# Four places in place of two for the normalised chunks of an attention and mixture-of-experts kernel

## The chip, the cores and the metric

The kernel runs on one core of one Trainium2 chip. The metric is the device time of one execution in microseconds (us). A core has TensorE (PE, matrix products, with its weight loads PEld), VectorE (DVE), ScalarE (ACT), GpSimd (POOL) and SyncE (SP, which issues DMA transfers here). They run their own instruction streams in order and meet at semaphores.

## The reference, cut to what matters

`x` is 64 x 64 tokens of width 128, that is 4096 rows. One layer of cross attention and one mixture-of-experts layer follow:

```python
x = x + xattn(layernorm(x), ctx, ctx, mask, Wq, Wk, Wv, Wo)      # 16 heads of width 8
h = layernorm(x) * ln_g + ln_b
logits = h @ Wr                                                   # 7 routed experts, top 2
gates = softmax(top2(logits))
routed = scatter_add(gates * ((silu(xe @ W1) * (xe @ W3)) @ W2))  # xe: the rows of each expert, capacity 366
shared = (silu(h @ W1s) * (h @ W3s)) @ W2s                        # F = 512
out = x + routed + shared
```

## The kernel before, in words

The 4096 tokens are 32 tiles of 128 rows (`NT` = 32). A pipeline of steps i = -2 to 35 (`pipeline`, L312) does the attention: in step i TensorE scores tile i, weighs the values of tile i-2, turns the probabilities of tile i-1, projects out tile i-4 and turns the attention output of tile i-3. The last four steps (32 to 35) have no tile to score and drain the pipeline. In each step ScalarE copies q and k, then `copy_att` (L786, the turned attention output that TensorE's `project_out`, L616, waits for), the values and `copy_probs`, and makes the exponentials. VectorE adds the attention to `x_sb` (`add_residual`) and takes each tile's statistics.

The rest works on chunks of four tiles (`CH` = 4, `NC` = 8 chunks). GpSimd turns the statistics into `rstd` and `shift` (`token_scale`, L465): tiles 0 to 23 in steps 28 and 29, and the last eight tiles (`SPLIT` = 24 on) after the pipeline, when the statistics of tile 31 are there. That counts the semaphore `t_scaled` to 1 and then to 2. A chunk is then normalised by `normalise_chunk`, four instructions of one tile each, on GpSimd (L445: chunks 0, 1, 3, 5, 7) or on ScalarE (L833: chunks 2, 4, 6). The result goes into `t_sb`, which has two places, chunk c into place c % 2. Two users read it: SyncE stores it to the array `normed` in HBM (L358 to L364), from which the experts' rows are gathered much later, and TensorE transposes it (`to_hidden`, L638). `await_chunk` (L298) makes the writer wait until both have done with the chunk that was in the place before, and for chunks 6 and 7 until `t_scaled` is 2, as they hold tiles 24 to 31.

VectorE scales the transposed chunk by `ln_g` and `ln_b` into `h_t` (`scale_chunk`, L1026), and TensorE computes the router's logits of it (`route`, L650).

The shared part is 8 units (one for a chunk) of four slots (`up`, L682: six matmuls of 512 columns; then `silu_slot` on ScalarE, L869; then `gate_slot` on VectorE, L1174; and `down` of the unit before, L704). The operands of `up` are split into a high and a low part: ScalarE makes the high part (`split_unit`, L853, and `split_weights`), GpSimd the low one (`lower_unit`, L453, and `lower_shared`, L499, for the shared weights); of unit 0 VectorE makes the low part. Slot f waits for the gating of slot f-2. The first five slots also carry the hidden work: slot 0 carries the transposes of chunks 2 and 3, and slots 1, 2, 3 and 4 those of chunks 4, 5, 6 and 7 (`CHUNKS_OF_SLOT`, L265). Slot 4 is slot 0 of unit 1, and it waits for the gating of slot 2.

The orders around the change, each written out by hand:

- GpSimd: chunk 0 in step 30, chunk 1 in step 31, `lower_shared`, chunk 3, `token_scale` of the last eight tiles, chunk 5, `lower_unit(1)`, chunk 7.
- ScalarE: step 32 (`copy_att(28)`, `copy_probs(31)`), `split_unit(0)` ahead of step 33, then after step 35 chunk 2, silu of slot 0, chunk 4, silu of slot 1, `split_unit(1)`, chunk 6, silu of slots 2 and 3.

`shared_room` (L121) has three parts of 1024 columns. The attention uses the first two (`shifted`, `probs`), and the gathered rows `xe` (L179) come to lie over all three after the chunks are stored.

Of the kernel before, what the change touches and what calls it, by code (L numbers as in the profile page):

```python
# [13 lines left out]
ACT = mybir.ActivationFunctionType  # L14
# [31 lines left out]
def xattn_moe(nc, x, turned, mask, w_by_in, ln_g, ln_b, wr, w1, w3, w2, w1s, w3s, w2s, normed, out):  # L46
# [24 lines left out]
    with ExitStack() as stack:  # L71
# [54 lines left out]
        att_inv = sb("att_inv", [P, H])  # L126
        att = sb("att", [P, 2, H, HD])
        att_t = sb("att_t", [P, P])
        t_sb = sb("t_sb", [P, 2, CH, D])
        h_t = sb("h_t", [P, NT * P])  # L130
        logits = sb("logits", [P, NT, E])

# [90 lines left out]
        att_projected = sem("att_projected")  # L223
        x1_ready = sem("x1_ready")
        stats_ready = sem("stats_ready")
        t_ready = [sem("t_ready0"), sem("t_ready1")]
        t_stored = [sem("t_stored0"), sem("t_stored1")]
        t_transposed = sem("t_transposed")
        h_ready = sem("h_ready")
        routed = sem("routed")  # L230
# [63 lines left out]
        def unit_part(n, part):  # L294

            return unit_parts[:, n % 2, part, 0:unit_width(n)]

        def await_chunk(engine, c):  # L298

            engine.wait_ge(t_scaled, 1 if (c + 1) * CH <= SPLIT else 2)  # L300
            at_least(engine, t_transposed, c - 1)
            at_least(engine, t_stored[c % 2], c // 2 * 16)

        block = stack.enter_context(nc.Block())

# [17 lines left out]
        @block.sync  # L323
        def _(sp):
            sp.dma_start(w_t[:, :, :], w_by_in).then_inc(w_loaded, 16)
            sp.dma_start(xc_t[:, 0, :, :], turned[:, 0, :, :]).then_inc(turned_loaded[0], 16)
            sp.dma_start(mask_rows[:, :, :], mask).then_inc(mask_loaded, 16)
            sp.dma_start(x_sb[:, 0:GROUP, :], x_tiles[:, 0:GROUP, :]).then_inc(x_loaded[0], 16)
            sp.dma_start(xc_t[:, 1, :, :], turned[:, 1, :, :]).then_inc(turned_loaded[1], 16)
            sp.dma_start(x_sb[:, GROUP:2 * GROUP, :], x_tiles[:, GROUP:2 * GROUP, :]).then_inc(x_loaded[1], 16)  # L330
            for n in range(2, RING):
                sp.dma_start(xc_t[:, n, :, :], turned[:, n, :, :]).then_inc(turned_loaded[n], 16)
            for n in range(2, 4):
                of = slice((n - 1) * NT // 4 if n == 3 else 2 * GROUP, NT // 2 if n == 2 else NT)
                sp.dma_start(x_sb[:, of, :], x_tiles[:, of, :]).then_inc(x_loaded[n], 16)
            sp.dma_start(g_col[:, :], ln_g.rearrange("(p a) -> p a", a=1)).then_inc(small_loaded, 16)
            sp.dma_start(b_col[:, :], ln_b.rearrange("(p a) -> p a", a=1)).then_inc(small_loaded, 16)
            sp.dma_start(wr_sb[:, :], wr).then_inc(small_loaded, 16)
            sp.dma_start(w1_sb[:, E, :], w1s).then_inc(shared_loaded, 16)
            sp.dma_start(w3_sb[:, E, :], w3s).then_inc(shared_loaded, 16)  # L340
            sp.dma_start(w2_sb[:, E, :, :], w2s.rearrange("(f p) d -> p f d", p=P)).then_inc(shared_loaded, 16)

            def load_expert(e, part):
                if part == 0:
                    sp.dma_start(w1_sb[:, e, :], w1[e, :, :]).then_inc(experts_loaded, 16)
                elif part == 1:
                    sp.dma_start(w3_sb[:, e, :], w3[e, :, :]).then_inc(experts_loaded, 16)
                else:
                    sp.dma_start(w2_sb[:, e, :, :], w2[e, :, :].rearrange("(f p) d -> p f d", p=P))\
                      .then_inc(experts_loaded, 16)  # L350

            for n in range(RING, NT):

                sp.wait_ge(projected, n - RING + 1)
                sp.dma_start(xc_t[:, n % RING, :, :], turned[:, n, :, :]).then_inc(turned_loaded[n % RING], 16)
                if n >= FIRST_WEIGHT and n - FIRST_WEIGHT < 3 * E:
                    load_expert((n - FIRST_WEIGHT) // 3, (n - FIRST_WEIGHT) % 3)
            with sp.Fori(0, NC // 2, 1) as pair:  # L358
                n = pair * 2
                for par in range(2):  # L360

                    sp.wait_ge(t_ready[par], pair + 1)
                    sp.dma_start(normed_tiles[:, bass.ds((n + par) * CH, CH), :], t_sb[:, par, :, :])\
                      .then_inc(t_stored[par], 16)  # L364
            sp.wait_ge(zero_ready, 1)
            sp.dma_start(out[T:T + P, :], zero_rows[:, :]).then_inc(out_stored, 16)
            with sp.Fori(0, NC, 1) as c:
                sp.wait_ge(summed, c + 1)
                sp.dma_start(out_tiles[:, bass.ds(c * CH, CH), :], x_sb[:, bass.ds(c * CH, CH), :]).then_inc(out_stored, 16)
            sp.wait_ge(scattered, 16 * EB * E)  # L370
# [3 lines left out]
        def _(pool):  # L374
# [70 lines left out]
            def normalise_chunk(c):  # L445

                await_chunk(pool, c)
                for t in range(c * CH, (c + 1) * CH):
                    ins = pool.tensor_scalar(t_sb[:, c % 2, t % CH, :], x_sb[:, t, :], rstd[:, t:t + 1],
                                             shift[:, t:t + 1], ALU.mult, ALU.add)  # L450
                ins.then_inc(t_ready[c % 2], 1)

            def lower_unit(n):  # L453

# [49 lines left out]

            pool.wait_ge(mask_ready, 1)
            pipeline(pool, step, {0: later_consts})
            lower_shared()
            normalise_chunk(3)
            for part in range(4):
                token_scale(SPLIT, NT, part)  # L510
            normalise_chunk(5)
            lower_unit(1)
            normalise_chunk(7)
            for n in range(2, NC):
# [1 line left out]


            pool.wait_ge(table_ready, 1)
            for par in range(2):
                pool.wait_ge(t_stored[par], 16 * (NC // 2))  # L520

            def gather(e):
                for k in range(EB):
# [21 lines left out]
        def _(pe):  # L545
# [90 lines left out]


            def to_hidden(c):  # L638
                pe.wait_ge(t_ready[c % 2], c // 2 + 1)
                if c < 2:  # L640
                    pe.wait_ge(shift_ready, NT)
                elif c == 3:
                    pe.wait_ge(x1_ready, NT)
                else:
                    pe.wait_ge(h_ready, c - 1)
                for k in range(CH):
                    ins = pe.transpose(hidden_bank(c)[:, k * P:(k + 1) * P], t_sb[:, c % 2, k, :], ident[:, :])
                ins.then_inc(t_transposed, 1)

            def route(c):  # L650
# [131 lines left out]
        def _(act):  # L782
# [50 lines left out]
            def normalise_chunk(c):  # L833

                await_chunk(act, c)
                for t in range(c * CH, (c + 1) * CH):
                    ins = act.activation(t_sb[:, c % 2, t % CH, :], x_sb[:, t, :], ACT.Identity,
                                         scale=rstd[:, t:t + 1], bias=shift[:, t:t + 1])
                ins.then_inc(t_ready[c % 2], 1)

            def split_weights(m):

# [20 lines left out]
                split_unit(0)  # L863


            pipeline(act, step, {NT - 3: lambda: split_weights(0), NT + 1: start_unit})
            normalise_chunk(2)

            def silu_slot(n, f):  # L869
                width = unit_width(n)  # L870
# [4 lines left out]

            for f in range(FB):
                silu_slot(0, f)
                if f == 0:
                    normalise_chunk(4)
                if f == 1:  # L880
                    split_unit(1)
                    normalise_chunk(6)
# [428 lines left out]
```

## Time and profile before

| | us |
|---|---|
| median of 3 runs | 320.66 |
| lowest and highest of them | 319.22, 322.18 |
| the profiled execution's own time | 319.04 |
| its span, first to last instruction | 317.2 |

Busy shares of the span are PE 87%, DVE 70%, ACT 48% and POOL 47%, and TensorE's mean granted clock is 0.973 of full speed (2.4 GHz). The attention pipeline fills the span up to about 150 us, the shared part runs from there to about 247 us, the experts follow, and from about 290 us the last scatters end the program. Times in the trace are microseconds from the span's start, and all windows below are in these. Where a timeline row merges several instructions (x4), its second number is the time from the start of the first to the end of the last. The idle time in brackets is what the engine waited just before the row, with what released it.

### The profile page before, as it was taken

Reading aid. Unit: us, or ns where it says so; the run is one execution under the profiler, and the core shown is the slowest. Engines: PE = TensorE matmul, PEld = TensorE weight load, DVE = VectorE, ACT = ScalarE, POOL = GpSimd, SP = SyncE. Lnnn points to the kernel's source line nnn. Section 1 sums busy time; section 2 is a strip of 40 time slices with the busy share of each in tenths; the row PEclk is TensorE's granted clock in tenths of the full one; section 3 lists DMA queues with packets and bytes.
Section 4 is the critical chain, followed back from the end, with each engine's and each line's share of the span. In section 5 each row is a group of like instructions: output and inputs, shape, how many; then the busy total and the mean of one; then the engine's idle time right before and its main releaser. Section 6 shows DMA issues by size and latency. Waiting matters only on the chain.

```text
span 317.2 us, 11937 instructions
## 1 busy us (share of the span) xinstructions
PE 275.9 (87%) x4969; PEld 235.4 (74%) x4969; DVE 222.2 (70%) x497; ACT 153.5 (48%) x301; POOL 149.4 (47%) x311
## 2 busy tenths in 40 slices
PE   3799989999999898967879998999999999999700
PEld 2577777778787677856658887888889999999700
DVE  4869978999999878895556769965447676667200
ACT  3268756777777776863742362212224445443100
POOL 6445444454555444792661101101037778555664
PEclk9999999999999999997999999999999999999965
DMA  6831333333333320020331101110102332332322
GB/s 197 247 93 37 104 103 103 95 110 102 106 103 105 99 75 4 4 71 2 85 90 39 36 0 33 35 33 0 35 1 84 85 85 41 28 33 25 27 26 25
DMA packets 26822, 20.66 MB, mean 65 GB/s; under 512 B 2496, under 2 KB 23744, under 8 KB 26768
## 3 DMA queue, kind: packets, MB, share of 16 engines
q1 hardware_dynamic: 23072, 17.14, 18.5%
q0 software_dynamic: 3696, 2.76, 6.6%
q8 instruction: 40, 0.66, 0.9%
q14 instruction: 14, 0.11, 0.1%
HBM read 14.25 MB, written 5.64 MB: 63 GB/s over the span
## 4 chain that ended last, share of the span: by engine, by line
PE 61%; DVE 12%; DMA 10%; issue 9%; POOL 4%; ACT 3%; POOLq 1%; SPq 0%; DVEq 0%; ACTq 0%
PE turned_probs L589 10%; PE turned_probs L718 8%; PE bank L604 7%; DMA out_rows<-ye,to_row 6%; PE scores L581 5%; PE scores L699 4%; PE scores L701 4%; PE scores L700 4%; PE bank L676 4%; PE scores L575 4%; POOL out_rows L538 4%; PE bank L559 4%; PE bank L620 2%; DMA normed<-t_sb 2%; PE bank L555 2%
## 5 line engine op out<-in xcount | busy, mean ns | idle before, releaser
L873 ACT ACTIVATE silu<-scores 128x512 f32<-128x512 f32 (+1 forms) x60 | 32.3, 540 | 85.3 <-PE scores L701 81.3
L1178 DVE TENSOR_TENSOR gated<-silu,scores 128x512 f32<-128x512 f32 (+1 forms) x60 | 36.9, 616 | 35.1 <-ACT silu L873 32.2
L462 POOL TENSOR_TENSOR k_masked<-qk,slot_mask 128x512 f32<-128x512 f32 x32 | 33.3, 1041 | 53.0 <-issue 37.3
L699 PE MATMUL scores<-unit_parts,w_high 128*128 128x512 f32 (+1 forms) x120 | 48.7, 406 | 2.1 <-DVE gated L1178 1.2
L793 ACT ACTIVATE probs_t<-turned_probs 128x1024 f32<-128x1024 f32 x32 | 32.8, 1024 | 35.0 <-PE turned_probs L589 34.9
L961 DVE TENSOR_REDUCE row_max<-scores 128x16 f32<-128x1024 f32 x32 | 39.2, 1224 | 13.8 <-PE scores L581 13.4
L718 PEld LDWEIGHTS turned_probs<-w_sb,gated 128*128 128x128 f32 x352 | 45.4, 191 | 3.6 <-DVE gated L1178 1.5
L718 PE MATMUL turned_probs<-w_sb,gated 128*128 128x128 f32 x352 | 46.6, 275 | 0.4 <-DVE gated L1178 0.4
L701 PE MATMUL scores<-unit_parts,w_low 128*128 128x512 f32 (+1 forms) x120 | 43.6, 363 | 0.0
L700 PE MATMUL scores<-unit_parts,w_high 128*128 128x512 f32 (+1 forms) x120 | 43.5, 362 | 0.0
L538 POOL DMA_INDIRECT out_rows<-ye,to_row x21 | 32.7, 1557 | 16.8 <-DMA out_rows<-ye,to_row 12.2
L967 DVE TENSOR_TENSOR shared_room<-scores,row_max 128x1024 f32<-128x1024 f32 x32 | 39.2, 1225 | 1.1
L806 ACT ACTIVATE shared_room<-shared_room,exp_scale 128x1024 f32<-128x1024 f32 x32 | 36.5, 1142 | 4.6 <-DVE shared_room L967 4.6
L589 PE MATMUL turned_probs<-ident,shared_room 128*128 128x128 f32 x256 | 36.6, 287 | 1.2 <-issue 1.2
L456 POOL TENSOR_TENSOR unit_parts<-h_t,unit_parts 128x512 fp32r<-128x512 f32 x7 | 9.2, 1311 | 58.2 <-ACT unit_parts L860 58.2
L604 PEld LDWEIGHTS bank<-v_block,probs_t 128*32 128x32 f32 x2048 | 21.7, 111 | 17.3 <-issue 16.7
L589 PEld LDWEIGHTS turned_probs<-ident,shared_room 128*128 128x128 f32 x256 | 28.6, 145 | 3.1 <-issue 1.4
L604 PE MATMUL bank<-v_block,probs_t 128*32 128x18 f32 x2048 | 25.2, 187 | 4.3 <-DVE att L986 2.2
L699 PEld LDWEIGHTS scores<-unit_parts,w_high 128*128 128x128 f32 x120 | 22.8, 190 | 5.3 <-issue 3.1
L525 POOL DMA_INDIRECT shared_room<-normed,from_row x21 | 21.2, 1012 | 11.4 <-issue 6.1
L701 PEld LDWEIGHTS scores<-unit_parts,w_low 128*128 128x128 f32 x120 | 22.6, 188 | 2.8
L700 PEld LDWEIGHTS scores<-unit_parts,w_high 128*128 128x128 f32 x120 | 22.9, 190 | 1.4
(180 smaller groups left out, 479.1 us busy)
## 6 DMA issues: line engine op xcount, KB each, us to landing
w_sb<-in_w SPq DMA_DIRECT2D x21, 256.0 KB, 2.8
xc_t<-in_turned SPq DMA_DIRECT2D x32, 128.0 KB, 2.1
normed<-t_sb SPq DMA_DIRECT2D x8, 256.0 KB, 2.8
out_rows<-x_sb SPq DMA_DIRECT2D x8, 256.0 KB, 2.3
x_sb<-in_x SPq DMA_DIRECT2D x2, 256.0 KB, 3.8
x_sb<-in_x SPq DMA_DIRECT2D x1, 512.0 KB, 5.4
shared_room<-normed,from_row POOLq DMA_INDIRECT x21, 2.7
out_rows<-ye,to_row POOLq DMA_INDIRECT x21, 3.3
```

The lines of the kernel that those rows point to most:

```text
L462: pool.tensor_tensor(k_masked[:, par, :, :], qk[:, par, 1, :].unsqueeze(1).to_broadcast([P, J, P]), slot_mask[:, :].unsqueeze(2).to_broadc ...
L538: pool.indirect_dma_start(out, bass.IndirectOffsetOnAxis(ap=to_row[:, s:s + 1].bitcast(U32), axis=0), ye[:, e % 2, k, :], None, compute_op ...
L589: ins = pe.transpose(turned_probs[:, c // 4, c % 4 * P:(c % 4 + 1) * P], probs[:, c * P:(c + 1) * P], ident[:, :])
L604: ins = pe.matmul(bank[6][rows, pair * W:(pair + 1) * W], probs_t[:, pair, rows], v_block[:, slot, quarter // 2, pair, :, :].rearrange("p ...
L699: pe.matmul(into, w_high[:, m % 2, k, columns], high, start=True, stop=False)
L700: pe.matmul(into, w_high[:, m % 2, k, columns], low, start=False, stop=False)
L701: ins = pe.matmul(into, w_low[:, m % 2, k, columns], high, start=False, stop=True)
L718: ins = pe.matmul(down_bank(n, k), gated[:, n % 2, f, k * P:(k + 1) * P], w2_sb[:, e, f, :], start=(f == 0), stop=(f == FB - 1))
L806: act.activation(probs[:, :], shifted[:, :, :].rearrange("p h k -> p (h k)"), ACT.Exp, scale=exp_scale[:, bass.ds(n, 1)]).then_inc(exp_rea ...
L961: dve.tensor_reduce(row_max[:, :].rearrange("p (g j) -> p g j", j=J), logits_of_rows, X, ALU.max)\
L967: dve.tensor_tensor(shifted[:, :, :].rearrange("p (g j) k -> p g j k", j=J), logits_of_rows, row_max[:, :].rearrange("p (g j) -> p g j", j ...
L1178: dve.tensor_tensor(gated[:, n % 2, f, 0:width], silu[:, f % 2, 0:width], bank[2 * (f % 2) + 1][:, 0:width], ALU.mult).then_inc(gated_read ...
```

## The change

`t_sb` with its two places goes, and four places take its place (`TR` = 4), chunk c in place c % 4: places 0 and 1 are the new tensor `t_low`, places 2 and 3 are the third part of `shared_room`. Semaphores, waits and stores follow: a writer waits for the transposes of chunk c-4 instead of c-2, and for the store of chunk c-4. SyncE's loop of two iterations of a pair is written out as eight stores. In GpSimd's order chunk 3 moves ahead of `lower_shared` and chunk 5 ahead of the second `token_scale`. In ScalarE's order chunk 2 moves from behind step 35 to ahead of step 32, and chunk 4 from between the silus of slots 0 and 1 to behind step 35.

```diff
-        t_sb = sb("t_sb", [P, 2, CH, D])
+        TR = 4
+        t_low = sb("t_low", [P, 2, CH, D])
+        t_high = shared_room[:, 2 * H * S:3 * H * S].rearrange("p (a c d) -> p a c d", a=2, c=CH)
...
+        def t_rows(c):
+            return (t_low if c % TR < 2 else t_high)[:, c % 2, :, :]
+
         def await_chunk(engine, c):
 
             engine.wait_ge(t_scaled, 1 if (c + 1) * CH <= SPLIT else 2)
-            at_least(engine, t_transposed, c - 1)
-            at_least(engine, t_stored[c % 2], c // 2 * 16)
+            at_least(engine, t_transposed, c - TR + 1)
+            at_least(engine, t_stored[c % TR], c // TR * 16)
...
-            with sp.Fori(0, NC // 2, 1) as pair:
-                n = pair * 2
-                for par in range(2):
-
-                    sp.wait_ge(t_ready[par], pair + 1)
-                    sp.dma_start(normed_tiles[:, bass.ds((n + par) * CH, CH), :], t_sb[:, par, :, :])\
-                      .then_inc(t_stored[par], 16)
+            for c in range(NC):
+                sp.wait_ge(t_ready[c % TR], c // TR + 1)
+                sp.dma_start(normed_tiles[:, c * CH:(c + 1) * CH, :], t_rows(c)).then_inc(t_stored[c % TR], 16)
...
             pipeline(pool, step, {0: later_consts})
+            normalise_chunk(3)
             lower_shared()
-            normalise_chunk(3)
+            normalise_chunk(5)
             for part in range(4):
                 token_scale(SPLIT, NT, part)
-            normalise_chunk(5)
             lower_unit(1)
             normalise_chunk(7)
...
-            for par in range(2):
-                pool.wait_ge(t_stored[par], 16 * (NC // 2))
+            for n in range(TR):
+                pool.wait_ge(t_stored[n], 16 * (NC // TR))
...
-            pipeline(act, step, {NT - 3: lambda: split_weights(0), NT + 1: start_unit})
-            normalise_chunk(2)
+            pipeline(act, step, {NT - 3: lambda: split_weights(0), NT: lambda: normalise_chunk(2), NT + 1: start_unit})
+            normalise_chunk(4)
...
             for f in range(FB):
                 silu_slot(0, f)
-                if f == 0:
-                    normalise_chunk(4)
                 if f == 1:
                     split_unit(1)
                     normalise_chunk(6)
```

## Rows read from the trace of the kernel before

**Rows 1.** The page's first part: busy us (share of the span) x instructions.
```profile
PE 275.9 (87%) x4969; PEld 235.4 (74%) x4969; DVE 222.2 (70%) x497; ACT 153.5 (48%) x301; POOL 149.4 (47%) x311
```

**Rows 2.** Windows: stretch, length, busy us (instructions) by engine, PEclk, DMA share, GB/s.
```profile
144.60:146.30 1.70, 1.53 (x8) 1.12 (x6) 1.11 (x6) 1.02 (x1) 0.00 (x0) 0.50 0.00 0
...
150.30:153.80 3.50, 3.43 (x79) 2.89 (x80) 2.42 (x7) 3.47 (x7) 1.86 (x7) 1.00 0.21 59
153.80:157.10 3.30, 2.07 (x41) 1.44 (x39) 1.89 (x5) 1.73 (x6) 2.33 (x12) 1.00 0.36 102
157.10:160.70 3.60, 2.42 (x42) 1.79 (x42) 1.59 (x3) 0.98 (x2) 3.11 (x12) 1.00 0.29 77
160.70:164.20 3.50, 3.02 (x47) 2.25 (x47) 1.66 (x4) 2.62 (x6) 1.88 (x3) 1.00 0.33 97
...
200.00:236.00 36.00, 36.00 (x213) 30.84 (x212) 22.18 (x47) 7.99 (x14) 3.91 (x3) 1.00 0.07 23
```

**Rows 3.** Chain of waits, 150 to 165 us: start, us on the chain, what.
```profile
150.31 1.65 ACT t_sb L837 x4
...
152.16 3.16 DMA normed<-t_sb
...
157.28 3.80 DMA normed<-t_sb
...
163.35 0.70 DVE gated L1178
...
164.19 0.47 PE scores L699
```

**Rows 4.** Timeline of ScalarE, 139 to 165 us: start, us, instruction [idle before <- releaser].
```profile
141.27 1.15 ACT L806 ACTIVATE shared_room<-shared_room,exp_scale 128x1024 f32<-128x1024 f32 x1 [0.21 <-DVE shared_room L967]
142.32 0.26 ACT L788 ACTIVATE att_t<-bank 128x128 f32<-128x128 f32 x1
144.67 1.02 ACT L793 ACTIVATE probs_t<-turned_probs 128x1024 f32<-128x1024 f32 x1 [2.09 <-PE turned_probs L589]
...
151.97 1.28 ACT L873 ACT_TABLE_LOAD   x1
...
155.43 1.65 ACT L837 ACTIVATE t_sb<-x_sb,shift,rstd 128x128 f32<-128x128 f32 x4 [1.57 <-DMA normed<-t_sb]
...
161.18 1.65 ACT L837 ACTIVATE t_sb<-x_sb,shift,rstd 128x128 f32<-128x128 f32 x4 [3.10 <-DMA normed<-t_sb]
```

**Rows 5.** Timeline of GpSimd, 134 to 172 us.
```profile
136.85 3.47 POOL L449 TENSOR_SCALAR t_sb<-x_sb,rstd,shift 128x128 f32<-128x128 f32 x8
140.29 2.52 POOL L502 TENSOR_TENSOR w_low<-w_sb,w_high 128x512 fp32r<-128x512 f32 x2
149.13 2.27 POOL L449 TENSOR_SCALAR t_sb<-x_sb,rstd,shift 128x128 f32<-128x128 f32 x4 [6.33 <-PE scores L647]
152.94 0.21 POOL L469 TENSOR_TENSOR variance<-stats_all 128x8 f32<-128x8 f32 x1 [1.53 <-DVE stats_all L997]
...
158.70 0.24 POOL L486 TENSOR_SCALAR shift<-shift 128x8 f32<-128x8 f32 x1
...
160.63 1.29 POOL L456 TENSOR_TENSOR unit_parts<-h_t,unit_parts 128x512 fp32r<-128x512 f32 x1
```

**Rows 6.** Timeline of TensorE and its weight loads, 139 to 165 us.
```profile
142.31 0.73 PE L604 MATMUL bank<-v_block,probs_t 128*32 128x18 f32 x64 [1.98 <-DVE att L986]
...
144.21 0.55 PEld L620 LDWEIGHTS bank<-w_t,att_t 128*128 128x128 f32 x2
...
157.13 0.66 PE L647 MATMUL turned_probs<-ident,t_sb 128*128 128x128 f32 x4 [1.26 <-ACT t_sb L837]
...
160.73 0.66 PE L647 MATMUL bank<-ident,t_sb 128*128 128x128 f32 x4 [1.18 <-POOL t_sb L449]
```

**Rows 7.** VectorE's instruction on line 986: one of its timeline, and the group's summary.
```profile
137.46 0.35 DVE L986 SCALAR_TENSOR_TENSOR att<-bank,row_any,att_inv 128x128 f32<-128x128 f32 x1
...
L986 DVE SCALAR_TENSOR_TENSOR att<-bank,row_any,att_inv x32: 350/351/352, 24.1 to 149.1; 128x128 f32<-128x128 f32 x32
```

More of the change, by code:

```diff
@@ L225, in xattn_moe @@
         stats_ready = sem("stats_ready")
-        t_ready = [sem("t_ready0"), sem("t_ready1")]
-        t_stored = [sem("t_stored0"), sem("t_stored1")]
+        t_ready = [sem(f"t_ready{n}") for n in range(TR)]
+        t_stored = [sem(f"t_stored{n}") for n in range(TR)]
         t_transposed = sem("t_transposed")
@@ L448, in normalise_chunk @@
                 for t in range(c * CH, (c + 1) * CH):
-                    ins = pool.tensor_scalar(t_sb[:, c % 2, t % CH, :], x_sb[:, t, :], rstd[:, t:t + 1],
+                    ins = pool.tensor_scalar(t_rows(c)[:, t % CH, :], x_sb[:, t, :], rstd[:, t:t + 1],
                                              shift[:, t:t + 1], ALU.mult, ALU.add)
-                ins.then_inc(t_ready[c % 2], 1)
+                ins.then_inc(t_ready[c % TR], 1)
             def lower_unit(n):
@@ L638, in to_hidden @@
             def to_hidden(c):
-                pe.wait_ge(t_ready[c % 2], c // 2 + 1)
+                pe.wait_ge(t_ready[c % TR], c // TR + 1)
                 if c < 2:
@@ L646, in to_hidden @@
                 for k in range(CH):
-                    ins = pe.transpose(hidden_bank(c)[:, k * P:(k + 1) * P], t_sb[:, c % 2, k, :], ident[:, :])
+                    ins = pe.transpose(hidden_bank(c)[:, k * P:(k + 1) * P], t_rows(c)[:, k, :], ident[:, :])
                 ins.then_inc(t_transposed, 1)
@@ L836, in normalise_chunk @@
                 for t in range(c * CH, (c + 1) * CH):
-                    ins = act.activation(t_sb[:, c % 2, t % CH, :], x_sb[:, t, :], ACT.Identity,
+                    ins = act.activation(t_rows(c)[:, t % CH, :], x_sb[:, t, :], ACT.Identity,
                                          scale=rstd[:, t:t + 1], bias=shift[:, t:t + 1])
-                ins.then_inc(t_ready[c % 2], 1)
+                ins.then_inc(t_ready[c % TR], 1)
             def split_weights(m):
```

## The prediction

> **What bounds the kernel now.** I began with the page's shares: TensorE is busy for 87% of the span [rows 1], so a change pays where TensorE waits. The table by windows shows such a place in the first slots of the shared part: from 153.8 to 164.2 us TensorE is busy for 2.07, 2.42 and 3.02 of 3.30, 3.60 and 3.50 us [rows 2], so 2.89 us of 10.4 are idle, at a granted clock of 1.00 (2.4 GHz). The chain of waits says what holds it: ScalarE normalises chunk 2 (150.31), its store takes 3.16 us, ScalarE normalises chunk 4 into the same place (155.43), that store takes 3.80 us, then chunk 6, and silu and gating of slot 2 lead to TensorE's slot 4 at 164.19 [rows 3]. ScalarE's timeline has the same two waits as idle time, 1.57 ahead of chunk 4 and 3.10 ahead of chunk 6 [rows 4]. So two places tie even chunks to each other by a DMA's landing. TensorE sees it three times: 1.26 us ahead of chunk 4's transposes, 1.18 ahead of chunk 5's (GpSimd makes that chunk only after its second `token_scale`) [rows 6], and ahead of slot 4.
>
> **The change, part by part.** I carry each stream forward from the last point where nothing moves.
>
> ScalarE, chunk 2 ahead of step 32. Its inputs are ready long before (the first 24 tiles are scaled before chunk 0 starts at 136.85 [rows 5]) and it waits for no place. It follows the last exponential, so it starts where `copy_att(28)` starts now, at 142.32 [rows 4], and pushes that copy back by four tiles. Four tiles take 1.65 us, and an instruction starts about 0.1 before its forerunner's end (141.27 + 1.15 against 142.32 [rows 4]), so the copy starts at 143.9 and ends at about 144.15. TensorE loads the copied weights at 144.21 [rows 6], behind the transposes of tile 31, and ScalarE's next work is at 144.67 [rows 4]. So the move is worth between nothing and about 0.1 us of delay, and as this is on the path that ends in TensorE's slot 0 I take 0.05. If that cover were thinner, everything behind it would slip: `project_out(28)`, VectorE's sums, chunk 0's transposes.
>
> ScalarE, chunk 4 behind step 35. It needs chunk 0's place, which is stored before step 32, and takes exactly the slot that chunk 2 has now, 150.31 to 151.96 [rows 3]. The table load for silu (1.28 us at 151.97 [rows 4]) and silu of slot 0 stay where they are.
>
> GpSimd, chunk 3 ahead of `lower_shared`. Eight tiles take 3.47 us [rows 5], so a chunk takes 1.74: chunk 3 runs from 140.29 to 142.03 and `lower_shared` (2.52 us) ends at 144.55 instead of 142.81. TensorE first needs it in slot 0, after 150.3: hidden, with some 5 us of cover.
>
> GpSimd, chunk 5 ahead of `token_scale`. It needs the transposes of chunk 1, which is the wait that now releases chunk 3 at 149.13 [rows 5]. So it takes that slot, 149.13 to 151.40, and `token_scale` still starts with the last statistics at 152.94 and ends at 158.94 [rows 5]. The cover is 1.5 us of idle time; without it `token_scale` would slip one for one.
>
> What these do to the slots. TensorE's slots 0 and 1 run as now. When it has routed chunk 2, chunk 4 is ready, so the transposes at 157.13 start the idle 1.26 earlier, at 155.87 [rows 6]. Between these and chunk 5's now lie 160.73 - 1.18 - 157.13 = 2.42 us of its own work [rows 6], so those start at 158.3 and find chunk 5 ready. Another slot of about 2.4 us leads to chunk 6's transposes at 160.7 and to the door of slot 4 at 161.1.
>
> **What is late next.** Chunk 6 holds tiles 24 to 27 and still waits for `token_scale`, 158.70 + 0.24 = 158.94 [rows 5]; with about 0.05 for the signal ScalarE starts it at 159.0 instead of 161.18 [rows 4]. Silu of slot 2 is queued behind it on ScalarE, and slot 4 behind that silu's gating. From the start of chunk 6 to slot 4 now is 164.19 - 161.18 = 3.01 us [rows 3, 4], so slot 4 starts at 162.0. TensorE is there at 161.1 and waits 0.9. `lower_unit(1)` (1.29 us [rows 5]) then follows `token_scale` directly and ends at 160.2, in time for slot 4; chunk 7 ends at 162.0, and its transposes come later.
>
> Gain at slot 4: 164.19 - 162.0 = 2.18 us. Less 0.05 for the late copy that is 2.1. Behind slot 4 I find nothing with a time of its own: TensorE is busy for 36.00 of 36.00 us from 200 to 236 [rows 2], the expert weights are long there, the gathers wait for a table made of these logits. So 2.1 us should reach the end.
>
> The rest. The eight written-out stores take SyncE's loop away, and nobody waits for SyncE; stores in the order of chunks still find their chunks in that order. The two more waits ahead of the gathers are for stores that landed 70 us before: 0, at most 0.1.
>
> Chunk 3 beside VectorE. Just after 141 VectorE's short instructions for tile 30 are on the chain, and GpSimd would scale tiles beside them instead of subtracting weights. VectorE's L986 took 0.35 at 137.46, beside the eight tiles of chunks 0 and 1, and 350 to 352 ns in all 32 cases [rows 5, 7]. I take 0; the bound from above is one GpSimd tile, 0.43 us. Below nothing is excluded, as GpSimd already works there now. The Trainium skill, SBUF — State Buffer, "Who interferes with whom", says that a VectorE instruction with two SBUF inputs and a GpSimd one that reads SBUF block each other fully, the later one waiting out the whole of the other. Were L986, with its two small operands in SBUF, such a case, the sum would be 1.7 in place of 2.1; the row at 137.46 speaks against it. GpSimd's 2.27 us for the chunk at 149.13, against 1.74 elsewhere, fits the rule, and chunk 5 inherits it with its cover.
>
> **Sum.** 319.04 - 2.1 = 316.9 us for a profiled execution. That execution is 1.6 us below the median of the three runs, so for the median I subtract from 320.66: 318.5, or 0.66% less. The median itself may sit anywhere in the runs' spread (319.22 to 322.18), and the profiled one pulls a little down; I say 318.4.
>
> **The rivals.**
>
> *A part is lost.* Half a microsecond to 1.6 of the gain goes: `copy_att(28)` is later than I lay out (its slack is 0.06 us), VectorE is held by a GpSimd tile (0.43), or VectorE's order (`scale_chunk(4)` ahead of gating slot 1) holds TensorE's slot 3. For it speaks the thin slack; against it the 0.9 us that TensorE has over at slot 4, which cover anything in the slots themselves. Gain 0.5 to 1.6, median near 319.6. Chance 0.18.
>
> *No gain.* The releasers of the waits are inferred; if chunks 4 and 6 waited for something else than the stores, or if the time comes back later (VectorE's routing work between 172 and 197), the time stays at 320.7. Against it: chunk 6's other conditions, chunk 4's transposes (157.8) and `token_scale` (158.94), were met 2.2 us before it started. Chance 0.05.
>
> *Slower, by TensorE's clock.* The clock is at 0.50 (1.2 GHz) from 144.6 to 146.3 [rows 2], after TensorE had idled 1.98 us up to 142.31 [rows 6]. The place is `copy_att(28)`: if ScalarE has to load a table for chunk 2's function behind the exponential (1.28 us [rows 4]), the copy ends at 145.4, TensorE idles another 1.2 us at the low clock, and may go into the slots without having risen. The busy 3.43 and 2.07 us of the next windows [rows 2] would take twice as long, +5.5; with 1.2 for the wait and -2.1 that gives +4.6, or 325. It becomes a loss once more than 2.1 us are lost, that is when the lower clock lasts over some 0.9 us of full-speed work beyond that wait. Against it: the same function now runs at 150.31 after that same exponential with no load between, the only load is the one for silu, and the slack argument gives a wait near zero. Chance 0.06.
>
> *Forecast as laid out.* Gain 1.6 to 2.4. Chance 0.71.
>
> **How the numbers follow.** A measurement of this kernel can tell about 1% (3.2 us) from no change. The forecast is inside that band, and a median 1.1 us luckier than 318.4 passes it; out of 0.71 I give 0.14 to that, and 0.02 to faster for a gain that I overlook. The rival with a part lost and the one without gain are within 1%, but for 0.01 each way. So faster 0.17, within 1% 0.76, slower 0.07. The range: the gain's ends 0.5 and 2.4 with a spread of medians of about 1 us give 316.4 to 321.0.
>
> **What would show it.** In the profile after: no idle time with the store as its releaser ahead of chunks 4 and 6; chunk 2 at 142.3 and no table load by it; `copy_att(28)` at 143.9 and TensorE's load of it at 144.2 to 144.3; transposes of chunk 4 at 155.9 and of chunk 5 at 158.3, without idle time before them; chunk 6 starting right after GpSimd's L486 near 159.0; and slot 4 of TensorE near 162.0 and waiting for the gating. I would be wrong if the copy slips by more than 0.3 us, if the granted clock after 148 us is under 1.00, if `token_scale` ends later than 159.1, or if the shift at slot 4 is not found again at the first gather of the experts' rows.

## The result, and the profile after

| | runs | median us | lowest to highest |
|---|---|---|---|
| before | 13 | 319.79 | 317.90 to 322.66 |
| changed | 13 | 317.90 | 315.88 to 322.80 |

The ratio is 0.9937, with a 95% interval of 0.9908 to 0.9966: about 2.0 us less, between 1.1 and 2.9. A second series of the changed kernel gave 0.9947 (0.9915 to 0.9979). The forecast was 318.4 us and 2.1 us less. The ratio leaves out the three runs of the changed kernel that lie more than 1.5% above its fastest (320.97, 321.85 and 322.80 us); in the second series no run lies so far out.

The profiled execution of the changed kernel was the longest of its 13, at 322.80 us. The page has its span, and the two lines that matter of its second part (each digit is a fortieth of the span):

```profile
span 320.9 us, 11907 instructions
...
PE   3698789998998989996999998999999999999700
...
PEclk9999999999999999997799999999999999999965
```

Its last attention exponential starts at 145.57 us, 4.3 later than in the trace before (141.27, [rows 4]), although nothing ahead of it is changed; over all the traces below that point lies between 139.7 and 145.9. So I count every trace from there. The trace's TensorE clock is the second difference: the two 7 in PEclk are stretches partly at 1.2 GHz. I took a second trace of the same kernel (after_again), which has its clock at full speed throughout this part. Its ScalarE timeline, whose last exponential starts at 143.74:

```profile
144.79 1.64 ACT L838 ACTIVATE shared_room<-x_sb,shift,rstd 128x128 f32<-128x128 f32 x4
146.34 0.26 ACT L789 ACTIVATE att_t<-bank 128x128 f32<-128x128 f32 x1
...
152.32 1.64 ACT L838 ACTIVATE t_low<-x_sb,shift,rstd 128x128 f32<-128x128 f32 x4
153.97 1.28 ACT L874 ACT_TABLE_LOAD   x1
...
161.01 1.65 ACT L838 ACTIVATE shared_room<-x_sb,shift,rstd 128x128 f32<-128x128 f32 x4 [2.37 <-POOL shift L487]
```

These are chunks 2, 4 and 6, the copy behind chunk 2, and silu's table load. The two idle times with a store as their releaser [rows 4] are gone; chunk 6 waits for GpSimd's `shift`. No load comes with chunk 2. GpSimd in the same trace:

```profile
151.14 2.28 POOL L450 TENSOR_SCALAR t_low<-x_sb,rstd,shift 128x128 f32<-128x128 f32 x4 [4.11 <-issue]
154.94 0.21 POOL L470 TENSOR_TENSOR variance<-stats_all 128x8 f32<-128x8 f32 x1 [1.52 <-DVE stats_all L996]
...
160.74 0.24 POOL L487 TENSOR_SCALAR shift<-shift 128x8 f32<-128x8 f32 x1
160.94 1.29 POOL L457 TENSOR_TENSOR unit_parts<-h_t,unit_parts 128x512 fp32r<-128x512 f32 x1
```

Chunk 5 sits where chunk 3 was [rows 5], `token_scale` starts 1.5 us behind it, and chunk 6 starts 0.03 us after the end of `shift`. TensorE, with the output weights of `project_out(28)`, the transposes of chunks 0, 4, 5 and 6, and slot 4:

```profile
146.64 0.49 PE L621 MATMUL bank<-w_t,att_t 128*128 128x128 f32 x2
...
147.08 0.60 PE L648 MATMUL scores<-ident,t_low 128*128 128x128 f32 x4
...
157.78 0.66 PE L648 MATMUL turned_probs<-ident,t_low 128*128 128x128 f32 x4
...
160.13 0.66 PE L648 MATMUL bank<-ident,t_low 128*128 128x128 f32 x4
...
162.72 0.66 PE L648 MATMUL turned_probs<-ident,shared_room 128*128 128x128 f32 x4 [0.16 <-ACT shared_room L838]
...
164.01 0.47 PE L700 MATMUL scores<-unit_parts,w_high 128*128 128x512 f32 x1 [0.64 <-DVE gated L1177]
```

The waits of 1.26 and 1.18 us [rows 6] are gone. What is left in this stretch is 0.16 and 0.64.

### The profile page after: what moved, and what is told of

It reads as the page before. It is cut to its first block, busy times and chain, and to the rows that moved or that the text cites. A ratio compares the mean times of both kernels' runs of the same rounds, so it can differ in the third digit from the quotient of the medians.

```text
span 320.9 us, 11907 instructions
## 1 busy us (share of the span) xinstructions
PE 276.9 (86%) x4969; PEld 236.6 (74%) x4969; DVE 222.4 (69%) x497; ACT 153.5 (48%) x301; POOL 149.5 (47%) x311
## 4 chain that ended last, share of the span: by engine, by line
PE 61%; DVE 12%; issue 10%; DMA 7%; POOL 5%; ACT 2%; POOLq 1%; SPq 0%; DVEq 0%; ACTq 0%
PE turned_probs L590 10%; PE turned_probs L719 8%; PE bank L605 6%; DMA out_rows<-ye,to_row 6%; PE scores L582 5%; PE scores L700 5%; PE scores L701 4%; PE scores L702 4%; PE bank L677 4%; POOL out_rows L539 4%; PE scores L576 4%; PE bank L560 3%; PE bank L621 2%; PE bank L556 2%; PE bank L557 2%
## 5 line engine op out<-in xcount | busy, mean ns | idle before, releaser
L700 PE MATMUL scores<-unit_parts,w_high 128*128 128x512 f32 (+1 forms) x120 | 49.3, 411 | 2.3 <-DVE gated L1177 1.4
L701 PE MATMUL scores<-unit_parts,w_high 128*128 128x512 f32 (+1 forms) x120 | 44.0, 366 | 0.0
```

The lines of the kernel that those rows point to most:

```text
L700: pe.matmul(into, w_high[:, m % 2, k, columns], high, start=True, stop=False)
L701: pe.matmul(into, w_high[:, m % 2, k, columns], low, start=False, stop=False)
```

## The experiments

Two measures serve in all of them: the start of chunk 0's transposes and the start of slot 4, both from the start of the last exponential (us), with what remains of the span behind that exponential. "Clock" says where TensorE was at 1.2 GHz between these points.

| trace | chunk 0 | slot 4 | rest of span | clock |
|---|---|---|---|---|
| before | 3.80 | 22.92 | 175.93 | low in the drain |
| before_again | 2.97 | 22.91 | 176.52 | low in slot 0 |
| before_fill | 3.39 | 21.86 | 175.11 | full |
| changed, first trace | 4.11 | 22.21 | 175.33 | low in the drain and slot 0 |
| after_again | 3.34 | 20.27 | 173.26 | full |
| places_only | 2.97 | 23.68 | 177.77 | low in slots 0, 3 |
| scalar_moves | 3.34 | 23.13 | 176.46 | low in slot 3 |
| gpsimd_moves | 2.98 | 19.90 | 173.06 | full |
| behind_copy | 2.98 | 19.88 | 172.88 | full |
| silu_first | 3.33 | 19.35 | 172.94 | full |
| both_orders | 2.98 | 19.00 | 172.57 | full |
| late_copy | 5.24 | 23.10 | 176.02 | low up to slot 0 |
| fill_clock | 3.34 | 20.28 | 173.98 | full |
| both_filled | 3.38 | 19.42 | 172.55 | full |

My theory: the changed kernel gains at slot 4 what the stores and the late chunk 5 had cost, down to the end of `token_scale`. The rivals are those of the prediction, and one that the first trace brought up: that the moved chunk 2 calls the low clock each time.

**after_again**: the changed kernel, no edit.

> The changed kernel as it is, once more. Measure: from the start of the last exponential to the start of TensorE's slot 4, which leaves the attention before it out. It was 22.92 us in the trace before; my forecast for the change was 20.8; the first trace of the changed kernel showed 22.21, with TensorE at the lower clock all through slot 0. Theory A (the change gives 2.1 us, and that trace lost 1.4 of it to TensorE's clock, which the change does not set): a trace in which the granted clock is 1.00 again from slot 0 on shows 20.7 to 20.9; median ratio to before 0.990 to 0.997. Rival B (chunk 2 ahead of copy_att(28) brings the long low clock on each time): the stretch is 22 us or more again and slot 0 takes 2.6 us in place of 1.6. Rival C (the change gives only 0.7 us by itself): 22.2 us at full clock.

Measured: 20.27 at full clock, ratio 0.9947 (0.9915 to 0.9979). B and C are out, as slot 4 is well below 22 us and the clock did not fall. The 1.94 us more of the first trace (22.21) went with its low clock. Of Theory A the cause holds and the figure does not: 20.27 is 0.4 to 0.6 us earlier than the 20.7 to 20.9 said, which were counted from the first trace of the kernel before, with its clock low in the drain. The two traces by windows, from about 8 to 12 us behind the exponential (slot 0); first the changed kernel's first trace, then after_again:

```profile
153.57:157.57 4.00, 3.43 (x10) 2.75 (x10) 2.44 (x7) 2.39 (x6) 2.26 (x4) 0.57 0.02 4
```

```profile
151.74:155.74 4.00, 3.73 (x82) 2.95 (x82) 2.92 (x8) 3.57 (x7) 2.40 (x7) 1.00 0.22 61
```

The granted clock is 0.57 against 1.00, and slot 0 alone fills the first window, while the second also holds the routing of a chunk (its many small matmuls make most of the 82).

**places_only**: four places, both orders as before.

```diff
-            normalise_chunk(3)
             lower_shared()
-            normalise_chunk(5)
+            normalise_chunk(3)
             for part in range(4):
                 token_scale(SPLIT, NT, part)
+            normalise_chunk(5)
...
-            pipeline(act, step, {NT - 3: ..., NT: lambda: normalise_chunk(2), NT + 1: start_unit})
-            normalise_chunk(4)
+            pipeline(act, step, {NT - 3: ..., NT + 1: start_unit})
+            normalise_chunk(2)
...
+                if f == 0:
+                    normalise_chunk(4)
```

> Four places with the old orders of ScalarE and GpSimd. Theory A: no store is waited for any more, but chunk 5 is still made behind the second token_scale, so TensorE waits for it as before (transposes at 19.5 us from the last exponential), slot 3 is late and slot 4 starts 0.7 us earlier than before, 22.2 us from the last exponential, at full clock. Gain 0.7 us, ratio near 0.998. Rival: the stores were the whole cost, and the places alone give the full 2.1 us (20.8 us, ratio 0.993).

Measured: ratio 1.0028 (0.9996 to 1.0060), slot 4 at 23.68. The rival is out, and even my 0.7 us did not come. No store is waited for, but TensorE's two waits have run together into one ahead of chunk 5's transposes, and behind it the clock falls. TensorE's timeline, transposes of chunks 5 and 6:

```profile
160.53 0.66 PE L648 MATMUL bank<-ident,t_low 128*128 128x128 f32 x4 [2.50 <-POOL t_low L450]
...
163.64 1.12 PE L648 MATMUL turned_probs<-ident,shared_room 128*128 128x128 f32 x4
```

Two windows of it:

```profile
162.00:164.00 2.00, 2.00 (x37) 1.24 (x37) 0.82 (x3) 0.60 (x1) 1.46 (x4) 0.50 0.59 183
164.00:166.00 2.00, 2.00 (x10) 1.74 (x8) 1.20 (x2) 0.00 (x0) 0.00 (x0) 0.71 0.57 168
```

The next transposes take 1.12 us in place of 0.66, at a clock of 0.50. The trace also bears on chunk 3, whose move is in none of my runs by itself. With four places and the old order GpSimd makes it from 141.74 to 143.50, and TensorE transposes it at 153.26, so moving it ahead of `lower_shared` can't be what gains.

**scalar_moves**: places and ScalarE's new order, GpSimd's order as before (the first part of the diff above).

> Four places and ScalarE's new order, GpSimd's order as before. Theory A: chunk 5 is late just as with the places alone (TensorE idle 2 to 2.5 us before its transposes, after which its clock fell), and copy_att(28) costs 0.36 besides; slot 4 at 22.5 us from the last exponential at full clock and at 23.7 with the fall; ratio 1.000 to 1.006. Rival: ScalarE's moves bring a part of the gain (below 22.0).

Measured: 1.0079 (1.0053 to 1.0105), a clear loss, and larger than the 1.006 at most that I had said; slot 4 at 23.13, between the 22.5 and 23.7 said, with TensorE idle 2.52 us for chunk 5 and the clock low behind it. The rival is out. Why the loss is 1.6 us larger than in places_only, of which the copy explains 0.36, is not shown; the two intervals touch.

**gpsimd_moves**: places and GpSimd's new order, ScalarE's order as before (the rest of that diff).

> Four places and GpSimd's new order, ScalarE's order as before (chunk 2 behind step 35, chunk 4 behind silu of slot 0). Theory A: chunk 4 starts right after silu of slot 0, 12.5 us from the last exponential, and ends 14.1, 0.4 before TensorE asks for it at 14.6; token_scale still sets chunk 6. So ScalarE's two moves are worth nothing: 20.7 to 20.9 us to slot 4 at full clock, same time as the changed kernel. Rival: chunk 4 comes late for slot 1 and some 0.5 to 1.5 us are lost against the changed kernel.

Measured: 0.9946 (0.9915 to 0.9978), slot 4 at 19.90. I had said 20.7 to 20.9, which was still the prediction's figure; against after_again's 20.27 it is 0.37 less. So chunk 5 ahead of `token_scale`, with a place for it, carries the whole gain, and ScalarE's two moves cost something in the traces (the ratios of the two kernels, 0.9946 and 0.9947, are alike). TensorE in this trace, last exponential at 145.94:

```profile
148.59 0.39 PE L621 MATMUL bank<-w_t,att_t 128*128 128x128 f32 x2
148.81 0.27 PE L614 MATMUL bank<-ident,att 128*128 128x128 f32 x1
148.92 0.60 PE L648 MATMUL scores<-ident,t_low 128*128 128x128 f32 x4
```

The product with the copied weights starts 2.65 us from the exponential here and 2.90 in after_again (146.64 - 143.74), right after the copy's end there (146.60).

**behind_copy**: chunk 2 right behind `copy_att(28)`, inside ScalarE's step 32.

```diff
                 if live(i - 4):
                     copy_att(i - 4)
+                if i == NT:
+                    normalise_chunk(2)
```

> The changed kernel with chunk 2 right behind copy_att(28) in step 32 in place of ahead of it. Theory A: the copy ends at 1.3 us from the last exponential, chunk 2 at 2.85, as tile 31's transposes end; chunk 0's transposes at 2.98, slot 4 at 19.9 to 20.0 at full clock, 0.36 less than the changed kernel, too little to see in the ratio (0.990 to 0.997). Rival: copy_probs(31) now comes late instead and holds the value products, 20.3.

Measured: chunk 0 at 2.98 and slot 4 at 19.88, as forecast; ratio 0.9919 (0.9877 to 0.9960). So the 0.36 us at chunk 0 and 0.39 at slot 4 come from chunk 2 standing ahead of the copy. They are read from the traces; the intervals of the ratios overlap.

**late_copy**: four more tiles on ScalarE ahead of chunk 2.

```diff
+            def spare_tiles():
+                act.wait_ge(t_scaled, 1)
+                for t in range(4):
+                    act.activation(silu[:, 1, t * P:(t + 1) * P], x_sb[:, 8 + t, :], ACT.Identity,
+                                   scale=rstd[:, 8 + t:9 + t], bias=shift[:, 8 + t:9 + t])
...
-            ... NT: lambda: normalise_chunk(2), ...
+            ... NT: lambda: (spare_tiles(), normalise_chunk(2)), ...
```

> The changed kernel with four more tiles of the same kind on ScalarE ahead of chunk 2 (tiles 8 to 11, written to a buffer that nobody reads), so copy_att(28) comes 1.55 us later still. It prices the step that I put at 0.05 us: at full clock the changed kernel's chunk 0 transposes start 3.34 us after the last exponential, and 2.98 without chunk 2 ahead of the copy. Theory A (the copy had no slack left at full clock, its lateness passes one for one to slot 4): chunk 0 transposes at 4.9, slot 4 at 21.8, if the clock stays at 1.00. Rival D, the slower one of the prediction (the late copy also holds TensorE at its lower clock into the slots): slot 0 takes 2.6 us in place of 1.6, slot 4 after 23 us, ratio to before above 1.000. Rival: the copy has slack and nothing moves.

Measured: 1.0038 (1.0007 to 1.0069), slot 4 at 23.10, chunk 0 at 5.24. So 1.53 us more on the copy move chunk 0 by 1.90 and slot 4 by 2.83. The rest is the clock, which in this trace stays low into slot 0:

```profile
153.58:157.58 4.00, 3.85 (x13) 3.06 (x14) 2.88 (x9) 1.30 (x6) 1.87 (x4) 0.50 0.00 0
```

This is the slower rival of the prediction, brought about here by the spare tiles. One trace shows where the clock is low. The mean granted clocks of the nine runs say that it is no single case: they are 0.952 to 0.970, 0.962 on average, against 0.970 for 28 runs of the kernel before in the same series. A stretch of 3 us at half speed makes 0.005 of the mean clock of a run of 318 us.

**fill_clock** and **before_fill**: five unread matmuls of 128 columns in TensorE's wait ahead of step 32's value products, in the changed kernel and in the kernel before.

```diff
+            def fill(columns):
+                pe.wait_ge(p_copied, NT - 1)
+                for _ in range(columns // P):
+                    pe.matmul(bank[4][:, 0:P], w_q[:, :], xc_t[:, (NT - 1) % RING, 0, :], start=True, stop=True)
...
-            pipeline(pe, step, {NT + 1: ...
+            pipeline(pe, step, {NT: lambda: fill(5 * P), NT + 1: ...
```

> The changed kernel with five matmuls of 128 columns that nobody reads (a bank that the next transposes overwrite) in TensorE's wait of some 2 us ahead of step 32's value products. Theory A (the lower clock in the drain comes from idle time of TensorE, in some executions only, and makes part of the spread): granted clock 1.00 from the last exponential to slot 4, slot 4 at 20.3, a median 0.3 to 0.8 us below the changed kernel's. Rival: the clock falls all the same, since TensorE idles in four more places of the drain; time unchanged. Rival: the filling delays the products by 0.3 us or more.

> The kernel before with the five unread matmuls ahead of step 32's value products. Theory A: granted clock 1.00 in the drain, chunk 0's transposes at 2.98 us, slot 4 at 22.1 us from the last exponential (22.92 in the first trace), ratio 0.998 to 1.000. So of the changed kernel's 2.65 us between the traces (22.92 to 20.27) 0.8 would be clock and 1.8 the change itself: 2.18 for the stores and chunk 5, less 0.36 for the late copy. Rival: 22.9 again, the fall has another cause than this wait.

Measured: fill_clock 0.9954 (0.9925 to 0.9983), slot 4 at 20.28: full clock, as after_again had it without filling, and no gain in the median. before_fill 0.9989 (0.9957 to 1.0021), slot 4 at 21.86. Both traces have the clock at 1.00. The mean granted clocks of all runs speak for the filling as the reason: 0.9747 over 12 runs of fill_clock against 0.9701 over the 25 of the changed kernel, and 0.9742 over 10 of before_fill against 0.9695 over 29 of the kernel before in the same series. Each difference is that of one stretch of some 3 us at the lower clock per run. No gain in time clear of the noise came with it. Chunk 0 at 3.39 and slot 4 at 21.86 are not the 2.98 and 22.1 that I had said for before_fill. What before_fill also shows is the kernel before at full clock, with the filling itself 0.4 us too long: its ten instructions run from 141.04 to 142.42, and TensorE's products would have started at 141.94. Rows of its timeline, last exponential at 140.89 (the filling, the end of `token_scale`, chunk 6, the transposes of chunk 5):

```profile
141.04 1.38 PE L641 MATMUL turned_probs<-xc_t,w_q 128*128 128x128 f32 x10 [0.78 <-ACT probs_t L798]
...
157.95 0.24 POOL L486 TENSOR_SCALAR shift<-shift 128x8 f32<-128x8 f32 x1
...
159.12 1.65 ACT L842 ACTIVATE t_sb<-x_sb,shift,rstd 128x128 f32<-128x128 f32 x4 [2.17 <-DMA normed<-t_sb]
...
159.99 0.66 PE L652 MATMUL bank<-ident,t_sb 128*128 128x128 f32 x4 [1.56 <-POOL t_sb L449]
```

Chunk 6 starts at 159.12, 0.93 us after `token_scale`'s end (158.19). In the first trace that was 161.18 - 158.94 = 2.24. The stores landed sooner here: from chunk 4's start to chunk 6's are 4.81 us, against 5.75 there.

**before_again**: the kernel before, one more trace.

> The kernel before as it is, one more trace. Its first trace had TensorE at the lower clock for some 3 us of the drain, which made tile 31's transposes long enough to hide a late copy_att(28). Theory A: where the clock stays at 1.00, chunk 0's transposes start 2.98 us after the last exponential in place of 3.80, slot 0 at 8.3 in place of 9.1, and slot 4 at 22.1 in place of 22.9, the chain through the two stores shifted as a whole. Where the fall comes again, 22.9. Rival: the kernel before is always at the lower clock there, so that part of the gain is the clock.

Measured: 22.91, with chunk 0 at 2.97 as forecast, but neither forecast for slot 4 fits its way there: the clock fell in slot 0 in place of the drain, `token_scale` came later, and for chunk 6 the store was no bound. ScalarE's chunk 6 and TensorE's transposes of chunk 5:

```profile
158.67 1.65 ACT L837 ACTIVATE t_sb<-x_sb,shift,rstd 128x128 f32<-128x128 f32 x4 [2.29 <-POOL shift L486]
...
160.43 0.66 PE L647 MATMUL bank<-ident,t_sb 128*128 128x128 f32 x4 [2.49 <-POOL t_sb L449]
```

Chunk 6 waits for `shift` in the kernel before too. Chunk 5, made behind `token_scale`, holds TensorE for 2.49 us.

**silu_first**: silu of slot 2 ahead of chunk 6 (`if f == 1: split_unit(1)`, then `if f == 2: normalise_chunk(6)`).

> The changed kernel with ScalarE's silu of slot 2 ahead of chunk 6 in place of behind it. Theory A (what is late next is token_scale, and it reaches slot 4 only through ScalarE's order): silu of slot 2 is done before token_scale ends, so chunk 6 is not delayed, slot 4 no longer waits for it, and slot 4 starts when TensorE is through with chunk 6's transposes: 19.8 us from the last exponential at full clock, 0.9 less than the changed kernel; ratio to before near 0.990. Rival: slot 4 is held by lower_unit(1) or by VectorE's order and nothing is gained (20.7).

Measured: slot 4 at 19.35, 0.92 less than after_again, where 0.9 were forecast (the 19.8 said was counted from 20.7); ratio 0.9905 (0.9871 to 0.9939). Of these 0.92 only 0.32 are left at the end of the span (172.94 against 173.26). Slot 5 starts 4.15 us after slot 4 in this trace against 3.77: TensorE's `down` in slot 4 now meets the gating of slot 3. The waits in this stretch have it:

```profile
PEld turned_probs L719 <- DVE gated L1178: 0.5, 1, 0.5
```

**both_orders**: gpsimd_moves with silu_first's order. **both_filled**: that with filling in three waits of the drain (`fill(4, 5)` ahead of step 32, `fill(1, 2)` behind the transposes of chunks 0 and 1).

> Four places, GpSimd's new order, ScalarE's old places for chunks 2 and 4, and silu of slot 2 ahead of chunk 6. Theory A: the two gains add, 0.36 from copy_att(28) and 0.92 from the silu: slot 4 at 19.0 us from the last exponential at full clock, 1.3 less than the changed kernel; ratio to before 0.986 to 0.992. Rival: TensorE waits for chunk 6 (token_scale) so that the 0.36 are not seen: 19.35.

> Four places, GpSimd's new order, ScalarE's old places for chunks 2 and 4, silu of slot 2 ahead of chunk 6, and unread matmuls in TensorE's waits of the drain: five ahead of step 32's value products, two behind the transposes of chunk 0 and two behind those of chunk 1. Theory A: slot 4 at 19.0 us, granted clock 1.00 in every execution, median below both_orders by up to 0.5 us, ratio to before 0.985 to 0.992. Rival: nothing more than both_orders, since the clock fell in few of its executions; or the filling stands in the way of the copy of the weights in steps 33 and 34 and costs 0.2 to 0.4.

Measured: both_orders has slot 4 at 19.00, to the digit, and the shortest rest of span but one (172.57), yet its ratio is 0.9932 (0.9906 to 0.9958), a miss against the forecast: that gain of 0.7 us over the changed kernel is below what runs can show. both_filled has the lowest ratio of all, 0.9892 (0.9859 to 0.9925), and a rest of 172.55. Its trace shows nothing that both_orders lacks (slot 4 at 19.42, with the filling's own 0.4), and the intervals overlap, so whether the filling helps the time stays open.

## Why the prediction was right, and where a step missed

**The outcome.** 2.1 us less were forecast and 2.0 (1.1 to 2.9) measured. The total lies well inside. Two terms of its sum were not as sized, and one gain went to the wrong part of the change. At full clock the traces give only 1.2 us (below), which is in the range of the rival *A part is lost* (0.5 to 1.6, by a late copy), not of the forecast as laid out (1.6 to 2.4); the runs, with 1.1 to 2.9, do not tell the two apart. So the path through chunks 5 and 6 is borne out, and that the totals agree within 0.1 us is luck. Two of the prediction's own signs of being wrong came up: the late copy cost more than 0.3 us, and in the first trace the clock was under 1.00 after 148 us. The 317.90 against 318.4 also rests on the kernel before, whose median is 319.79 over 13 runs, 0.87 less than over the three that the forecast started from. Two small sums do not come out: the terms given for the range, 320.66 less 2.4 and less 1, make 317.3 for its lower end and not 316.4, and 1% below 320.66 is 0.9 us under 318.4, not 1.1. The measured median lies inside either range.

**What is late next: right.** Chunk 6 hangs on `token_scale`, starts 0.03 us after it (0.05 said) and leads to slot 4 in 164.01 - 161.01 = 3.00 us (3.01 said). TensorE waits 0.16 + 0.64 = 0.80 us (0.9 said), and silu_first moved slot 4 by 0.92 us.

**The order of slots: right.** Transposes of chunks 4 and 5 without idle time before them, 157.78 and 160.13, a slot of 2.35 us (2.42 and about 2.4 said).

**The pass to the end: right.** From slot 4 to the first gather are 236.67 - 164.19 = 72.48 us before. In after_again and then in the changed kernel's first trace (slot 4 at 167.78) the gather starts at:

```profile
236.45 1.23 POOL L526 DMA_INDIRECT shared_room<-normed,from_row  x1 [5.28 <-DVE slot_gate L1171]
```

```profile
240.21 1.23 POOL L526 DMA_INDIRECT shared_room<-normed,from_row  x1 [5.28 <-DVE slot_gate L1171]
```

That is 72.44 and 72.43, and from slot 4 to the end of the span 152.99 and 153.12 against 153.01. A gain at slot 4 reaches the end. silu_first qualifies this: there the next slot took part of it back.

**The late copy: mis-sized, 0.36 us in place of 0.05.** I read its cover off [rows 6], where TensorE loads the copied weights at 144.21, 2.94 us from the exponential. That time was set by tile 31's transposes at the lower clock ([rows 2], 0.50). I noted the low clock and used it for a rival, and did not ask what the cover is without it. At full clock TensorE is there at 2.65, before the copy's end at 2.86. after_again against gpsimd_moves and behind_copy shows the price: 0.36 us at chunk 0's transposes, 0.37 and 0.39 at slot 4.

**The stores: mis-sized.** The 2.18 us rest on one execution in which they landed in 3.16 and 3.80 us [rows 3]; the whole group in that trace lies between 2.3 and 3.8 with a median of 2.7. In before_fill the store held chunk 6 for 0.93 us beyond `token_scale`, and in before_again not at all. Nor was the store what set slot 4 in those two traces: TensorE starts slot 4 right behind chunk 6's transposes, and these come one slot after those of chunk 5, for which it had waited. The work on the change's own stretch is clearer from chunk 0's transposes on, where neither copy nor drain enters: to slot 4 they take 18.47 us in before_fill and 16.93 in after_again. So at full clock the change gives 1.54 us there, less 0.36 for the copy: 1.2. The two kernels with filling agree as far as their noise allows: 0.9954 against 0.9989 is 1.1 us.

**The credit: given to the stores, due to chunk 5.** I named the stores as what ties the chunks. The chain of waits named them too [rows 3], but behind them stood chunk 5, late on GpSimd by almost as much. Places alone gave nothing, and gpsimd_moves gave all. The new order of GpSimd with two places was not run. I estimate from the rows of the kernel before that it would lose: chunk 5 would wait until chunk 3 in its place is transposed (153.45 + 0.66 = 154.11 in that trace) and stored, and as a chunk takes 1.75 us, `token_scale` could not start before 155.86, in place of 152.94 [rows 5].

**The clock: not shown to make up the rest.** 1.2 us at full clock against 2.0 in the runs leaves 0.8, inside the interval. Of the five traces with GpSimd's old order, four show the low clock between the last exponential and slot 4; of the nine with the new one, two do (one of them with the copy delayed by the spare tiles). That suggests fewer falls, but two things speak against it. In the two traces of the kernel before that have a fall, it comes in the drain or in slot 0, ahead of the waits that the change takes away; only in places_only and scalar_moves does one follow TensorE's wait for chunk 5. And the mean granted clock of all runs is not higher with the change: 0.970 over 25 runs, against 0.971 over 92 of the kernel before, while with the filling it is (0.974 to 0.975). So the 0.8 us may be noise, and their cause stays open. What falls cost is shown: with one in the drain and one in slot 0, slot 4 of the changed kernel is at 22.21, and with none at 20.27.

**The rule on shared ports: rightly not used.** With the GpSimd tiles of chunk 3 beside VectorE no instruction of VectorE's got longer: in after_again GpSimd makes chunk 3 from 142.79 to 144.54, and L986, L985 in the changed kernel, took 0.35 us at 144.18. It took the same at 146.01 in the first trace, beside `lower_shared`, and at 141.60 beside chunks 0 and 1. So the 0.43 us that were the bound did not come. The Trainium skill, SBUF — State Buffer, "Who interferes with whom", has a VectorE instruction with two SBUF inputs and a GpSimd one that reads SBUF exclude each other. The trace agrees with that for another pair: GpSimd's chunk 5 ran beside VectorE's L1033, which has two SBUF inputs (after_again, 0.68 us at 151.56), and took 2.28 us against 1.75 for chunk 3, as chunk 3 did in that place before the change.

## What to carry to other kernels

When a chain of waits names a transfer, ask which producer would be late with the transfer gone: here it was a chunk queued behind a serial calculation, and more buffers without the new order brought nothing. A cover measured in one trace holds only at that trace's clock and that trace's DMA landing; before a step is put down at nothing, read both again from a second execution. Compare traces from a common instruction just ahead of the change, since what lies before it moved by 6 us between executions here.

## What the runs showed of the hardware that I had not expected

- TensorE's granted clock fell to 0.50 (1.2 GHz) in the same kernel in one execution and not in the next: behind a wait of 2.15 us it fell (the changed kernel's first trace), behind 2.18 us it did not (after_again). Behind 2.49 us it did not in before_again, and behind 2.50 and 2.52 it did in places_only and scalar_moves. Five unread matmuls in the wait of the drain went with a mean clock of the runs that is higher by 0.005, and with no time gained that the runs can show.
- The attention ahead of the change ends between 139.7 and 145.9 us by its last exponential. Its chain has pieces in which the engine waits for nothing that the profile shows. Up to that point they are 9.2% of the chain in the first trace of the changed kernel and 5.6% in behind_copy, that is 13.4 and 7.8 us, and the difference is most of the 5.85 us between these two. Pieces of 1.0 to 1.7 us lie in the early tiles of TensorE, in shorter executions too (one of 1.74 in before_again). This is a larger spread than the 2 us by which the median moves, and its cause stays open.
